# Turning the gated hidden rows with a DMA instead of TensorE, and cutting their product into f16 parts

**Trace summary.** One profiled execution on the slowest core, in us unless ns is written; L12 is line 12 of the kernel. 1 busy time (PEld: TensorE's weight loads), 2 busy tenths in 40 slices (PEclk: granted clock), 3 DMA queues, 4 the chain that ended last, 5 costly groups with the idle time before them and its releaser, 6 DMA issues.

```text
span 2747.2 us, 49222 instructions
## 1 busy us (share of the span) xinstructions
PE 2615.7 (95%) x18350; PEld 1585.3 (58%) x18350; DVE 2293.1 (83%) x5243; ACT 1272.5 (46%) x1821; POOL 382.8 (14%) x595
## 2 busy tenths in 40 slices
PE   5799999869999999999999999999999999999996
PEld 4798888834555555555555555555555555555554
DVE  6678888768888888888888888888888888888884
ACT  1588888644343444434343443434343443434341
POOL 2133333100010101011010101011010101011010
PEclk9899999979999999999999999999999999999998
DMA  9985555436656565666656565655656565655642
GB/s 297 354 299 155 155 155 155 154 76 139 138 131 151 119 153 126 150 127 144 141 129 153 118 152 128 149 130 140 140 130 154 121 149 130 147 134 135 146 95 47
DMA packets 736704, 408.20 MB, mean 149 GB/s; under 512 B 678702, under 2 KB 678702, under 8 KB 736376
## 3 DMA queue, kind: packets, MB, share of 16 engines
q1 hardware_dynamic: 720072, 342.59, 52.9%
q10 hardware_dynamic: 10672, 41.94, 3.8%
q0 software_dynamic: 5760, 20.97, 3.4%
HBM read 146.38 MB, written 93.39 MB: 87 GB/s over the span
## 4 chain that ended last, share of the span: by engine, by line
PE 83%; DVE 9%; issue 3%; ACT 3%; POOL 1%; DMA 0%; ACTq 0%; DVEq 0%; SPq 0%; POOLq 0%
PE ps L951 20%; PE ps L953 19%; PE ps L954 19%; PE ps L960 4%; PE ps L961 4%; PE ps L962 4%; PE ps L980 2%; PE ps L872 2%; DVE stats L1118 2%; PE ps L1006 1%; ACT mreg L642 1%; PE ps L888 1%; PE ps L899 1%; DVE mreg L1178 1%; PE ps L990 1%
## 5 line engine op out<-in xcount | busy, mean ns | idle before, releaser
L951 PE MATMUL ps<-w_hi,zreg 128*128 128x512 f16 x1264 | 482.9, 382 | 1.2 <-DMA zreg<-greg 1.2
L953 PE MATMUL ps<-w_lo,zreg 128*128 128x512 f16 x1264 | 481.1, 381 | 0.0
L954 PE MATMUL ps<-w_hi,zreg 128*128 128x512 f16 x1264 | 480.7, 380 | 0.0
L953 PE MATMUL ps<-mreg,zreg 128*128 128x512 f16 x1264 | 479.6, 379 | 0.0
L954 PE MATMUL ps<-mreg,zreg 128*128 128x512 f16 x1264 | 479.6, 379 | 0.0
L951 PE MATMUL ps<-mreg,zreg 128*128 128x512 f16 x1264 | 479.6, 379 | 0.0
L754 ACT ACTIVATE greg<-greg,sc 128x1024 f16<-128x1024 f32 x79 | 90.7, 1148 | 434.7 <-DVE greg L1406 434.7
L595 POOL TENSOR_TENSOR phi<-phi,z 128x1024 f32<-128x1024 f32 x79 | 151.3, 1915 | 852.8 <-DVE z L1395 852.8
L725 ACT ACTIVATE xn<-zreg,mv 128x1024 f32<-128x1024 f32 x79 | 98.0, 1241 | 332.4 <-POOL mv L591 332.4
L763 ACT ACTIVATE exb<-exb 128x73 f32<-128x73 f32 x79 | 21.0, 266 | 477.5 <-DVE exb L1323 477.5
L951 PEld LDWEIGHTS ps<-w_hi,zreg 128*128 128x128 f16 x1264 | 123.7, 98 | 157.3 <-issue 21.8
(11 more groups left out here) (267 smaller groups left out, 5544.8 us busy)
## 6 DMA issues: line engine op xcount, KB each, us to landing
xreg<-in_x_dram SPq DMA_DIRECT2D x156, 512.0 KB, 4.6
greg<-agg_rows SPq DMA_DIRECT2D x78, 512.0 KB, 5.1
out_dram<-zreg SPq DMA_DIRECT2D x78, 512.0 KB, 3.4
agg_rows<-zreg ACTq DMA_DIRECT2D x10, 2048.0 KB, 15.0
agg_rows<-zreg ACTq DMA_DIRECT2D x16, 1024.0 KB, 5.6
zreg<-in_L_gnn_W_dram SPq DMA_DIRECT2D x1, 4096.0 KB, 14.5
agg_rows<-zreg ACTq DMA_DIRECT2D x1, 4096.0 KB, 13.8
zreg<-in_L_mix_Wo_dram SPq DMA_DIRECT2D x2, 1536.0 KB, 8.4
```

What stands on the lines that cost most here:

```text
L951: pe.matmul(bank(4 + h), lhs[:, c, :], u_hi[:, c, cols], start=(quarter == 0 and c == 0), stop=False)
L953: pe.matmul(bank(4 + h), lhs[:, c, :], u_lo[:, c, cols], start=False, stop=False)
L954: mm = pe.matmul(bank(4 + h), lhs[:, C + c, :], u_hi[:, c, cols], start=False, stop=(quarter == 3 and c == C - 1))
```

**Starting point.**

- median of 3 runs: 2749.29 us (2748.51 to 2749.43)
- profiled execution: 2749.82 us, span 2747.2 us, mean granted clock 0.984
- TensorE (PE) busy: 2615.7 us, 95% of the span
- VectorE (DVE) busy: 2293.1 us, 83%
- ScalarE (ACT) busy: 1272.5 us, 46%
- GpSimd (POOL) busy: 382.8 us, 14%
- chain that ended last: PE 83%, DVE 9%, issue 3%, ACT 3%
- DMA queue q1, share of 16 engines: 52.9%
- the four transposes of a tile, issue to landing: 4.3 to 4.9 us each

**Task.**

```python
xn = _layernorm(x)
x = x + gnn(xn, edge_index, W, b) + mix(xn, Wq, Wk, Wv, Wo)
# the feed-forward part, on flat = _layernorm(x): 10000 x 1024
shared = _swiglu(flat @ w_in.T) @ w_out.T            # hidden 32
...                                                  # gate: best of 2 groups, top 2 of its 4 experts
w_se = jnp.zeros((S, NUM_EXPERTS)).at[rows, topi].add(topv)
h = _swiglu(flat @ w1.T)                             # hidden 32
for e in range(NUM_EXPERTS):
    routed = routed + h * w_se[:, e:e + 1] @ w2[e].T # 8 x (32 -> 1024)
return x + shared + routed
```

**Change tried.**

- The 288 hidden values of a row lie together in `hall`. ScalarE writes their high f16 part to `hst` between the two halves of the elu, VectorE the low part, and a fifth DMA transpose a tile turns five blocks of 128 into `hT`. The three TensorE turns and the two copies out of PSUM go, as do three small VectorE copies of the gate.
- The product is 14 f16 matmuls (7 pairs of blocks for each half). It stands behind mix part 6 and `fin`, instead of between mix parts 4 and 5.
- The weights are no longer turned by TensorE ahead of pass 1. They are loaded in its first nine steps, scaled by a power of two (VectorE, with two small matmuls), split by GpSimd in eleven steps of pass 1 and turned by four DMA transposes into `wf`.
- `walk1`, the order of pass 1, is written out in full instead of with hardware loops.
- The output add multiplies by `o_inv` to take the scales back.

```diff
@@ walk1 @@
-            for t in range(P1_FIRST):
+            for t in range(P1_BEFORE):
                 step(Tile(t))
-            with eng.Fori(0, P1_A) as i:
+            for e in range(ET):
                 for u in range(RING):
-                    step(Tile(P1_FIRST + u, i))
...
-            with eng.Fori(1, ET // 2 - 1) as i:
-                for k in range(2):
-                    period(Edges(k, i), Tile(first + RING * k, i * 2))
...
+                    edge(Edges(e), u)
+                    step(Tile(P1_BEFORE + RING * e + u))
+                edge(Edges(e), RING)
@@ jobs ahead of pass 1 @@
-        JOBS = ([("w", c, h) for c in range(C) for h in range(2)] + [("fin", c, 0) for c in range(C)]
-                + [("wo", 0, h) for h in range(2)] + [("w2", g, h) for g in range(NGRP) for h in range(2)])
+        JOBS = ([("w", c, h) for c in range(C) for h in range(2)] + [("fin", c, 0) for c in range(C)])
+        W2_FROM, W2_STEPS, W2_TURNS = 10, 11, (5, 7, 10, 11)
@@ SyncE, pass 1, ahead of the load of the next tile's weights @@
+                if t.base <= NEXP:
+                    e = t.base
+                    sp.wait_ge(job_done, 2 * C)
+                    sp.dma_start(w2cat[:, :, e * HID:(e + 1) * HID],
+                                 (w2[e] if e < NEXP else w_out).rearrange("(n p) h -> p n h", p=P)).then_inc(w2_loaded, 16)
+                if t.base - W2_FROM - 5 in W2_TURNS:
+                    k = W2_TURNS.index(t.base - W2_FROM - 5)
+                    r = slice(2 * k, min(2 * k + 2, 7))
+                    sp.wait_ge(w2_staged, k + 1)
+                    sp.dma_start_transpose(wf[:, r, :].rearrange("p r (n m) -> p (r n) m", m=P),
+                                           staging[k % 3][:, 0:(r.stop - r.start) * D]).then_inc(wf_loaded, 16)
@@ SyncE, pass 2, behind the transpose of nT @@
+                if o.within(NT):
+                    wait(sp, ffn_done, count_of(o - 1, 2, 2))
+                    sp.wait_ge(h_lo, count_of(o, 1, 1))
+                    sp.dma_start_transpose(hT[:, :, :], hst[:, :]).then_inc(hT_loaded, 16)
@@ GpSimd, pass 1 @@
+                if 0 <= t.base - W2_FROM - 5 < W2_STEPS:
+                    stage_w2(t.base - W2_FROM - 5)
@@ ScalarE, pass 2 @@
                 if n.within(NT):
                     wait(act, a_lo, count_of(t, 2, 2))
-                    for h in range(2):
...
+                    elu(n, 0)
                 if o.within(NT):
-                    act.wait_ge(h_turned, count_of(o, 1, 1))
-                    wait(act, ffn_done, count_of(t - 3, 2, 2))
-                    act.activation(hwT_hi[:, :, :].rearrange("p c n -> p (c n)"), ps[:, 0, 0:2 * P], ACT.Copy)\
+                    act.wait_ge(gate_chain, count_of(o, GATE_N, GATE_N))
+                    wait(act, hT_loaded, count_of(o, 16, 0))
+                    act.activation(hst[:, 0:HK], hall[:, 0:HK], ACT.Copy, scale=s_h).then_inc(h_hi, 1)
+                    act.activation(hst[:, 2 * HK:2 * HK + HID], hall[:, NEXP * HID:HK], ACT.Copy, scale=s_h)\
                        .then_inc(h_hi, 1)
-                    act.activation(sh3T[:, :], ps[0:3 * HID, 0, 2 * P:3 * P], ACT.Copy).then_inc(h_hi, 1)
+                if n.within(NT):
+                    elu(n, 1)
@@ TensorE, pass 2 @@
                     mix(t, 1)
                     mix(t, 2)
-                if last:
-                    pe.wait_ge(gate_chain, count_of(o, GATE_N, GATE_N))
-                    for g in range(NGRP):
-                        pe.transpose(ps[:, 0, g * P:(g + 1) * P],
-                                     hw[:, g * EPG:(g + 1) * EPG, :].rearrange("p e h -> p (e h)"), ident[:, :])
-                    pe.matmul(ps[0:3 * HID, 0, 2 * P:3 * P], sh3[:, :].bitcast(F32), ident[:, :],
-                              start=True, stop=True).then_inc(h_turned, 1)
                 if now:
-                    mix(t, 3)
-                    mix(t, 4)
...
+                    for k in range(3, 7):
+                        mix(t, k)
                 if post:
                     pe.wait_ge(nT_loaded, count_of(p, 16, 16))
                     for c in range(C):
                         mm = thrice(bank(1)[:, 0:FIN], nT[:, c, :], nT[:, C + c, :], fin_hi[:, c, :],
                                     fin_lo[:, c, :], c == 0, c == C - 1)
                     mm.then_inc(fin_done, 1)
+                if last:
...
+                    pe.wait_ge(hT_loaded, count_of(o, 16, 16))
+                    wait(pe, out_ready, count_of(t - 3, 2, 2))
+                    for h in range(2):
+                        cols = slice(h * HALF, (h + 1) * HALF)
+                        for k, r in FFN_PARTS:
+                            rows = slice(0, FFN_LAST if k == 4 else P)
+                            mm = pe.matmul(bank(6 + h), hT[rows, k, :], wf[rows, r, cols], start=(r == 0),
+                                           stop=(k == 4))
+                        mm.then_inc(ffn_done, 1)
                 if now:
-                    mix(t, 6)
                     mix(t, 7)
@@ VectorE, pass 1 @@
+                if t.base == W2_FROM:
+                    dve.wait_ge(w2_loaded, 16 * (NEXP + 1))
+                    do_w2(max_abs(mx[:, 2:3], w2cat.rearrange("p n k -> p (n k)")))
...
@@ VectorE, gate_out @@
-                do(dve.tensor_copy(sh3[:, 0:HID], hs[:, 0:HID]))
-                do(dve.tensor_tensor(sh3[:, HID:2 * HID], hs[:, 0:HID], sh3[:, 0:HID].bitcast(F32), ALU.subtract))
-                do(dve.tensor_copy(sh3[:, 2 * HID:], hs[:, 0:HID]))
@@ VectorE, pass 2 @@
                 if post:
                     low(p, n_hi, n_lo, ns, xn2[:, :], LN_SCALE)
+                if last:
+                    dve.wait_ge(h_hi, count_of(o, 2, 2))
+                    dve.scalar_tensor_tensor(hst[:, HK:2 * HK], hall[:, 0:HK], s_h, hst[:, 0:HK], ALU.mult,
+                                             ALU.subtract).then_inc(h_lo, 1)
                 if prep:
...
-                if last:
-                    dve.wait_ge(h_hi, count_of(o, 2, 2))
-                    dve.tensor_tensor(hwT_lo[:, :, :].rearrange("p c n -> p (c n)"), ps[:, 0, 0:2 * P],
-                                      hwT_hi[:, :, :].rearrange("p c n -> p (c n)").bitcast(F32), ALU.subtract)\
-                       .then_inc(h_lo, 1)
...
-                        dve.tensor_tensor(x_, bank(6 + h), x_, ALU.add).then_inc(out_ready, 1)
+                        dve.scalar_tensor_tensor(x_, bank(6 + h), o_inv, x_, ALU.mult, ALU.add).then_inc(out_ready, 1)
```

More of the change, by code:

```diff
@@ L92, in gps_layer @@
     assert NGRP == 2 and HID == 32 and NEXP == 8
+    HK = (NEXP + 1) * HID
+    FFN_PARTS = ((0, 0), (0, 2), (1, 1), (1, 3), (2, 4), (3, 5), (4, 6))
+    FFN_LAST = 3 * HID
     G_ROWS = (NT + 1) * P
@@ L98, in gps_layer @@
     P1_A = (NT - P1_FIRST - RING * ET - 4) // RING
-    assert P1_A >= 1 and ET % 2 == 0 and ET >= 6
+    assert P1_A >= 1
     agg = nc.dram_tensor("agg_rows", (G_ROWS, D), F32, kind="Internal").ap()
@@ L118, in sem @@
             return ctx.enter_context(nc.semaphore(name))
[L122 to L127, removed]
+        wf = sb("wf", [P, 7, D], F16)
+        hT = sb("hT", [P, 5, P], F16)
+        hst = sb("hst", [P, 5 * P], F16)
+        hall = sb("hall", [P, HK + HID])
+        hs = hall[:, NEXP * HID:]
         w_hi = sb("w_hi", [P, C, D], F16)
@@ L150, in gps_layer @@
         oha_dst = ohn
-        w2rows = mreg[:, 5 * D + 768:7 * D + 768].rearrange("p (n e h) -> p n e h", n=C, e=NEXP)
         assert ET * (P + 2 * NT) <= 5 * D + 768
@@ L155, in gps_layer @@
         worows = wrows
+        w2cat = zreg[:, 0:C * HK].rearrange("p (n k) -> p n k", n=C)
         zeros = zreg[:, 8 * D:9 * D]
@@ L176, in gps_layer @@
         x1T = phi[:, :].rearrange("p (c n) -> p c n", c=C)
-        wout3 = phi[:, 0:3 * HID * C].rearrange("p (n k) -> p n k", n=C)
         ksb = sb("ksb", [P, D])
@@ L229, in gps_layer @@
         row = sb("row", [1, 4])
-        sc = sb("sc", [P, 14])
-        (s_w, s_q, s_f, s_m, s_t, s_y, s_a, t_inv, q_inv, f_inv, q_ninv, f_ninv, tmp0, tmp1) = [
-            sc[:, k:k + 1] for k in range(14)]
+        sc = sb("sc", [P, 17])
+        (s_w, s_q, s_f, s_m, s_t, s_y, s_a, t_inv, q_inv, f_inv, q_ninv, f_ninv, tmp0, tmp1, s_2, s_h, o_inv) = [
+            sc[:, k:k + 1] for k in range(17)]
         z16 = sb("z16", [P, H])
@@ L245, in gps_layer @@
         rec = sb("rec", [P, 1 + NSIL])
-        hs = sb("hs", [P, NSIL])
         gt = sb("gt", [P, NEXP, NEXP])
@@ L249, in gps_layer @@
         rank = sb("rank", [P, NEXP])
-        hw = sb("hw", [P, NEXP, HID])
-        sh3 = sb("sh3", [P, 3 * HID], F32R)
+        staging = [xT[:, :, :].rearrange("p k n -> p (k n)"), nT[:, :, :].rearrange("p k n -> p (k n)"),
+                   ns[:, :, :].rearrange("p k n -> p (k n)")]
         ps = ctx.enter_context(nc.psum_tensor("ps", [P, 8, HALF], F32))
@@ L319, in gps_layer @@
         n_hi, n_lo, nT_loaded = sem("n_hi"), sem("n_lo"), sem("nT_loaded")
```

(137 more changed lines are left out.)

7 lines of the change are left out of this document (removed).

**Predicted.** TensorE was taken to pace pass 2, with a second loop nearly as long limiting the gain to 0.4 us a step: 2749 - 32 (steps) - 7 (weight turns) - 5 (pass 1 loops) + 3 = 2708 us, range 2678 to 2732.

**After the run.** Change in run time: +0.15%.

The changed kernel takes 2754.09 us (median of 14 runs, 2751.16 to 2757.67) against 2749.94 us (14 runs, 2747.99 to 2751.52) for the kernel before: ratio 1.0015, 95% interval 1.0008 to 1.0022. It is 4 us slower, where 42 us less were forecast.

What follows compares the result with a forecast made beforehand.

Steps and rivals of the forecast that it cites:

- the sum for this loop: Pass 2, VectorE's loop: about 26.2 us, plus about 0.6 for two copies, less 0.36 for the low part: about 26.4 us.
- TensorE gets 0.7 us a step lighter: Pass 2: hidden-row turns and the cheaper f16 product take TensorE alone from 26.8 to 26.1 us a step.
- A second loop of about 26.2 us closes behind it: Pass 2: layer norm, elu, VectorE and gate close on themselves; a VectorE step less its 0.63 us mix wait is about 26.2 us.
- The copies between the elu halves add about 0.6 us: Pass 2, second loop: the two copies put between the elu halves lengthen this chain by about 0.6 us.
- The low part, taken off the later stretch, gives 0.36 us back: Pass 2, VectorE: the change takes the 0.36 us low part off the later stretch of the second loop.
- TensorE and the loop are two separate bounds: Pass 2: TensorE alone would step in 26.1 us; the second loop closes on itself, without VectorE's 0.63 us wait for mix.
- The way to the other side: Pass 2: copies and late product lengthen VectorE's loop to 27.1 us; pass 1 loses 10 us; about 2770 us, slower 0.06.
- the class to which the forecast gave 0.04: Whole kernel: the changed kernel's time lies within 0.2% of the kernel before, chance 0.04.
- The fifth transpose has slack: Pass 2: the added fifth DMA transpose of a tile has microseconds of slack.
- Preparation and pass 1: 9 us less: Ahead of and in pass 1: weight turns give about 7 us, written-out loops about 5, staging costs about 3.
- all of the staging: Pass 1: staging the weights (GpSimd, a VectorE maximum of about 2.5 us, nine loads of short rows) costs about 3 us.

**Why the prediction was wrong.**

The main cause: a step of pass 2 isn't set by TensorE any more but by a loop over VectorE, GpSimd and ScalarE (from the layer norm through the elu and VectorE's adds to the next layer norm), and the change made that loop 26.98 us long, 0.14 us more than the 26.84 us of a step in the kernel before, where TensorE was busy throughout. The 0.7 us that left TensorE bought nothing. With ScalarE's two copies and VectorE's low part put back behind the elu, and all else of the change kept, the step was 26.47 us and the kernel took 2714.65 us, 39 us less. The step of the prediction that failed is the sum for this loop: it took 0.36 us off for the low part, which gave nothing, and left out 0.12 us of slower output adds.

Point by point:

- *TensorE gets 0.7 us a step lighter.* Right. The f16 product took 3.03 us instead of 3.29, the 0.43 us of turns went, and TensorE's busy time in a step fell from 26.84 to 26.17 us. Over the whole program it fell by 48 us, where 55 us were forecast for pass 2 alone.
- *A second loop of about 26.2 us closes behind it.* Right in size. With the second FFN product moved late in the kernel before, so that VectorE never waited for it or for mix, four extra ScalarE copies between the elu halves gave a step of 27.49 us. The same copies had added 1.29 us to a step without that move (28.13 against 26.84 us), and 27.49 less 1.29 is 26.20.
- *The copies between the elu halves add about 0.6 us.* Right: two runs that differ only in the place of these copies had steps of 27.11 and 26.47 us, 0.64 us apart (2764.52 and 2714.65 us), and from the layer norm's last operation on VectorE to the second elu add it is 7.73 us instead of 7.09. The trace has the two copies at 0.52 and 0.30 us, each started some 0.1 us before the record ahead of it ended. The Trainium skill, ScalarE: Activation LUTs, section "What ACT_TABLE_LOAD costs", gives an activation 186 ns plus 0.833 ns a column, 93 ns more for a scale by pointer, and 93 ns of overlap between neighbours: by that the pair is an estimated 0.64 us, and the trace agrees.
- *The low part, taken off the later stretch, gives 0.36 us back.* This is the step that failed. It gives nothing against the kernel before. Behind it VectorE adds a bias from two SBUF operands while GpSimd multiplies `phi`, and that add ends 0.55 us after GpSimd does, whenever it starts: 1.56 us long when it started at 1223.79, 1.92 us long when the low part no longer stood ahead of it. From the reciprocal's end to its end it is 2.53 us in both kernels. Put back late, the new low part cost 0.13 us, and not by its own length: GpSimd took 2.03 us instead of 1.90 beside it.
- *Not in the sum: the output adds.* With the scale `o_inv` the two together take 1.40 us of VectorE instead of 1.28, 0.12 us a step on the loop. The rest of the loop, from the second elu add to the layer norm's last operation on VectorE, grew by as much: 19.25 us in the changed kernel, 19.13 us with the late product and the extra copies in the kernel before (means of 12 steps each). No run changed the adds alone.

The sum with measured terms: 26.20 + 0.64 + 0.12 = 26.96 us, against 26.98 measured and 26.4 forecast. The forecast's was 26.2 + 0.6 - 0.36. A step was forecast 0.4 us shorter, 32 us in all; it came out 0.14 us longer, 10.6 us over 76 steps. That is 43 of the 46 us by which the forecast missed; the other parts (start, pass 1, the last steps and the end) nearly cancel.

The Trainium skill, SBUF — State Buffer, section "SBUF: two separate sides", says that VectorE and GpSimd share one pair of ports as an exclusive lock: an operation of GpSimd, or one of VectorE with two SBUF inputs against an operation of GpSimd that reads SBUF, holds it for the whole instruction and the other waits. The trace agrees, though it doesn't show the ports themselves: the bias add with two SBUF inputs stretched from 0.75 to 1.92 us, the mix add ahead of it, one of whose two tensor inputs is in PSUM, ran beside GpSimd in 0.66 us, and the low part from PSUM left GpSimd at 1.90 us where the one with two SBUF inputs made it 2.03.

- *TensorE and the loop are two separate bounds.* Wrong for the kernel before. There a longer loop closes through TensorE, with no slack: VectorE's low part ended at 2001.66 and the product that needs it started at 2001.76, and product and mix behind it then released VectorE. So four extra ScalarE copies cost their full 1.29 us a step (2849.21 us), though VectorE had a wait of 0.63 us in every step. With the product moved late as well, 0.64 of it went (27.49 us, 2801.46 us). So the late place, which the change gives to the product as well, takes this loop away. On its own it gave nothing: the kernel before with only the product late took 2754.74 us, as TensorE was full. The changed kernel with the product in its early place wasn't run. The low part in the kernel before, and the last matmul ahead of the product:

```profile
2001.30 0.36 DVE L1398 TENSOR_TENSOR hwT_lo<-ps,hwT_hi 128x256 fp32r<-128x256 f32 x1
...
2001.55 0.38 PE L954 MATMUL ps<-w_hi,zreg 128*128 128x512 f16 x1
```

- *The way to the other side* was named: copies, output adds and gate lengthen the loop. It was put at 27.1 us and 2770 us. The copies and the adds were that cause; the late product wasn't, since the step fell to 26.47 us with it in place. The outcome, 0.15% slower, lies in the class to which the forecast gave 0.04.
- *The fifth transpose has slack.* Right for the changed kernel: it was issued at 2002.49, it takes 3.1 us to land (median), the product started at 2007.22, and TensorE didn't wait for it from 1200 to 2700 us. With the low part written late, in the 26.47 us kernel, TensorE waited for it in 36 of 53 steps (9.6 us in all), without setting the step.
- *Preparation and pass 1: 9 us less.* Wrong by 6 us. The start of pass 1 came 9.6 us sooner (first layer norm at 96.95 instead of 106.51 us), but the first tile of pass 2 reached its second layer norm only 2.8 us sooner (621.3 instead of 624.1 us). The nine loads of short rows hold up those of `x`: VectorE waited 9.4 us for `x` early in pass 1, and without the nine loads 2.7 us. Without them the kernel took 2746.96 us, 7 us less; 3 us were forecast for all of the staging. What writing out the loops of pass 1 gave wasn't measured alone.

The account of the span, by the starts of the second layer norm: 2.8 us less up to the first, 10.6 us more over the next 76 steps, 6.5 us less in the last two intervals, where no tile is prepared ahead and the loop is short, and 3.9 us more in the end, where the transposing DMA and the gate's chain are exposed. Together 5.2 us more, which is 2752.4 less 2747.2.

**What to carry to other kernels.**

When an engine is busy for a whole step, work out the length of the loop next in line, through every engine and wait in it, before pricing work taken off the busy engine; and don't take a wait out of that loop as slack until you have seen what releases the engine it waits for. Moving an operation off a stretch gives its time back only if something else on the stretch, here a VectorE add held by GpSimd, doesn't end at the same moment anyway. A copy costs most where it splits a chain (between the elu halves, 0.64 us of the step) and can cost nothing a few operations later (behind the elu the chain took 7.10 us, and 7.09 us without the copies), so try the other place before giving up a change.

**What the runs showed of the hardware.**

- The two copies of 288 and 32 columns, 0.52 and 0.30 us long in the records, cost 0.64 us between two dependent chains on ScalarE, since the next instruction starts before the last one's record ends.
- A VectorE operation with two SBUF inputs (128 x 512, f32) that alone takes 0.75 us took up to 1.92 us beside GpSimd's 1.90 us product, and ended 0.54 to 0.55 us after it.
- TensorE's records showed it busy for 26.84 of 26.84 us in the kernel before, and VectorE waited 0.63 us for it in every step; still 1.29 us more on ScalarE cost 1.29 us a step (28.13 us). The product started 0.10 us after its low part was written (2001.66 to 2001.76) and 0.21 us after the matmul ahead of it, the usual distance: the records show no lost time, and there was no slack.
- The new transposing DMA of five blocks of 128 x 128 landed 3.1 us after its issue (median), the four larger ones of the changed kernel 4.4 to 5.1 us.
